# Transposing quantised weights by DMA instead of by TensorE and ScalarE, in an attention and feed-forward kernel

**Trace summary.** One profiled execution on the slowest core, in us unless ns is written; L12 is line 12 of the kernel. 1 busy time (PEld: TensorE's weight loads), 2 busy tenths in 40 slices (PEclk: granted clock), 3 DMA queues, 4 the chain that ended last, 5 costly groups with the idle time before them and its releaser, 6 DMA issues.

```text
span 512.2 us, 7864 instructions
## 1 busy us (share of the span) xinstructions
PE 479.9 (94%) x2282; PEld 284.4 (56%) x2282; DVE 331.1 (65%) x522; ACT 233.8 (46%) x332; POOL 242.0 (47%) x197
## 2 busy tenths in 40 slices
PE   6998898999898779899999999999999999999997
PEld 3564555555443334388544458854445884444685
DVE  5999999999889988942277871147776104555311
ACT  3978687789867467532244430024443002333100
POOL 5656565588336656742256652026556102544300
PEclk9999999999999999899999999999999999999999
DMA  7344444441212112001000000100000010000011
GB/s 186 98 96 94 102 82 104 84 96 27 41 23 41 20 20 41 0 14 45 25 0 0 0 0 22 41 20 0 0 0 0 20 41 22 0 0 0 0 42 41
DMA packets 12432, 19.08 MB, mean 37 GB/s; under 512 B 1152, under 2 KB 5248, under 8 KB 12416
## 3 DMA queue, kind: packets, MB, share of 16 engines
q0 software_dynamic: 5504, 6.29, 8.5%
q1 hardware_dynamic: 6912, 12.59, 7.7%
HBM read 20.97 MB, written 4.19 MB: 49 GB/s over the span
## 4 chain that ended last, share of the span: by engine, by line
PE 57%; DVE 20%; issue 14%; ACT 4%; DMA 2%; POOL 1%; DVEq 0%; ACTq 0%; SPq 0%; POOLq 0%
PE pair L843 32%; PE acc L864 23%; DVE w_q L527 4%; DVE w_q L522 4%; DVE w_q L531 3%; ACT half_b L351 2%; DVE w_q L539 2%; DMA X<-x 1%; DVE w_sum L502 1%; DVE X L496 1%; DVE w_q L535 1%; PE x_bank L789 1%; DVE h L678 1%; ACT scale_b L353 1%; DVE normed L491 1%
## 5 line engine op out<-in xcount | busy, mean ns | idle before, releaser
L843 PE MATMUL pair<-x2T,WT 128*128 128x512 f16 (+1 forms) x1024 | 227.0, 383 | 0.0
L843 PEld LDWEIGHTS pair<-x2T,WT 128*128 x1024 | 100.1, 99 | 119.7 <-issue 4.7
L295 POOL TENSOR_TENSOR sq_acc<-sq_acc,silu 128x512 f32<-128x512 f32 x64 | 99.7, 1558 | 127.8 <-ACT silu L437 127.8
L864 PE MATMUL acc<-WpT,h_hi 128*128 128x512 f32 x256 | 101.2, 395 | 0.0
L864 PE MATMUL acc<-WpT,h_lo 128*128 128x512 f32 x256 | 99.8, 390 | 0.0
L678 DVE TENSOR_TENSOR h<-silu,pair 128x512 f32<-128x512 f32 x64 | 43.9, 685 | 53.6 <-PE pair L843 48.0
L437 ACT ACTIVATE silu<-h 128x512 f32<-128x512 f32 x64 | 40.2, 628 | 83.7 <-DVE h L678 83.7
L422 ACT ACTIVATE silu<-pair 128x512 f32<-128x512 f32 x64 | 37.8, 591 | 76.4 <-PE pair L843 76.4
L779 PE MATMUL acc<-scores,VT 128*128 128x512 f32 x128 | 58.6, 601 | 8.8 <-DVE X L496 8.8
L721 DVE SCALAR_TENSOR_TENSOR X<-acc,inv_rms,X 128x512 f32<-128x512 f32 (+1 forms) x16 | 12.0, 750 | 71.8 <-PE acc L864 66.8
L864 PEld LDWEIGHTS acc<-WpT,h_hi 128*128 128x128 f32 x256 | 48.1, 188 | 10.0
(11 more groups left out here) (75 smaller groups left out, 549.8 us busy)
## 6 DMA issues: line engine op xcount, KB each, us to landing
X<-x SPq DMA_DIRECT2D x16, 256.0 KB, 2.9
C<-ctx SPq DMA_DIRECT2D x16, 256.0 KB, 2.6
w_in<-w_gate_up POOLq DMA_DIRECT2D x16, 256.0 KB, 3.9
out<-X SPq DMA_DIRECT2D x16, 256.0 KB, 2.0
w_in<-w_proj POOLq DMA_DIRECT2D x8, 256.0 KB, 4.0
```

The costliest lines, as they stand in the source:

```text
L295: nc.gpsimd.tensor_tensor(sq_acc[:, :], sq_acc[:, :], silu[cc % 2][:, :], ALU.add).then_inc(acc_ready, 1)
L843: last = nc.tensor.matmul(pair[p][:, side, :], w[:, k * P:(k + 1) * P], rows, start=(k == 0 and part == 0), stop=(k == KD - 1 and part == 1))
L864: last = nc.tensor.matmul(acc[u % 2][:, :], rows[:, c, u * P:(u + 1) * P], WpT[:, c, :], start=(c == 0 and part == 0), stop=(c == HC - 1 a ...
```

**Starting point.**

| what | value |
|---|---|
| time, median of 3 runs | 514.05 us (513.53 to 514.06) |
| span of the profiled execution | 512.2 us |
| PE, DVE, ACT, POOL busy | 479.9, 331.1, 233.8, 242.0 us |
| chain that ended last, by engine | PE 57%, DVE 20%, issue 14%, ACT 4%, DMA 2% |
| L771 PE, transposes of weights, x192 | 15.2 us busy |
| DMA over the span | 19.08 MB, mean 37 GB/s |

**Task.**

```python
def ternary_quant(w_fp32, g=GROUP_SIZE):
    w = w_fp32.astype(jnp.bfloat16)
    w_g = w.reshape(-1, g)
    scale = jnp.clip(jnp.mean(jnp.abs(w_g), axis=-1, keepdims=True), 1e-08, None)
    q = jnp.clip(jnp.round(w_g / scale), -1, 1)
    w_hat = (q * scale).reshape(w.shape)
    return w + jax.lax.stop_gradient(w_hat - w)

# attention, with Q = layernorm(x), K = V = ctx
x1 = x + einsum('bvn,bnm->bvm', V, sigmoid(einsum('bdn,bdm->bnm', Q, K) / sqrt(128)))
# feed-forward on layernorm(x1)
gate, up = split(einsum('bsd,hd->bsh', layernorm(x1), ternary_quant(w_gate_up)))
h = silu(gate) * up
out = x1 + einsum('bsh,dh->bsd', rms_norm(h), ternary_quant(w_proj))
```

**Change tried.** Each quantised piece is transposed by one DMA from `w_q` in SBUF to SBUF, issued by SyncE: pieces of `w_gate_up` go straight into `WT`, pieces of `w_proj` into `wp_t`, two buffers in the half of `x2T` that the first block leaves unused, from which ScalarE copies them into `WpT`. SyncE's loop now holds, in program order, a load, a transpose, a load, a transpose. TensorE's transposes of weights and ScalarE's copies into `WT` are gone, and so is the bf16 identity. `ss_bank` has a PSUM tile of its own. The waits of VectorE (`q_mask`), ScalarE and TensorE on the transposes are now on the DMA's semaphores, one for each buffer of `w_q`. In TensorE's first block the loop over four groups is written out.

```diff
+        wp_t = [x2T[:, TPB + i, :].bitcast(BF16).rearrange("p (c r) -> p c r", r=P) for i in range(2)]
...
+            def turn_gu(n, p):
+                sp.wait_ge(w_quant, n + 1)
+                dst = WT[:, 2 * n:2 * n + 2, :] if isinstance(n, int) else WT[:, bass.ds(n * 2, 2), :]
+                sp.dma_start_transpose(dst.rearrange("p a (k r) -> p (a k) r", r=P),
+                                       w_q[p][:, :]).then_inc(w_turned[p], 16)
+            def turn_proj(m):
+                sp.wait_ge(w_quant, GU_STEPS + m + 1)
+                wait(sp, wp_ready, m - 1)
+                sp.dma_start_transpose(wp_t[m % 2][:, :, :], w_q[m % 2][:, :]).then_inc(w_turned[m % 2], 16)
             load(0, 0)
             load(1, 1)
-            with sp.Fori(1, B // 2) as i:
-                for p in range(2):
-                    load(i * 2 + p, p)
+            load(2, 0)
+            load(3, 1)
+            turn_gu(0, 0)
+            with sp.Fori(2, B // 2) as i:
+                load(i * 2, 0)
+                turn_gu(i * 2 - 3, 1)
+                load(i * 2 + 1, 1)
+                turn_gu(i * 2 - 2, 0)
+            for n in range(GU_STEPS - 3, GU_STEPS):
+                turn_gu(n, n % 2)
+            for m in range(WP_STEPS):
+                turn_proj(m)
...
-            def wt_out(n):
-                act.wait_ge(wt_done, n + 1)
-                nc.scalar.activation(dst.rearrange("p a n -> p (a n)"), w_bank[:, :], ACT.Copy).then_inc(wt_ready, 1)
...
             def wp_out(j, f):
-                act.wait_ge(wt_done, j * 2 + (GU_STEPS + f + 1))
+                act.wait_ge(w_turned[f], j * 16 + 16 * (GU_STEPS // 2 + 1))
                 dst = WpT[:, CPS * f:CPS * (f + 1), bass.ds(j * P, P)]
-                nc.scalar.activation(dst, w_bank[:, :].rearrange("p (c d) -> p c d", d=P), ACT.Copy).then_inc(wt_ready, 1)
+                nc.scalar.activation(dst, wp_t[f][:, :, :], ACT.Copy).then_inc(wp_ready, 1)
...
-            def q_mask(n, p):
-                wait(dve, wt_done, n - 1)
+            def q_mask(n, p, turned):
+                wait(dve, w_turned[p], turned)
...
-            def transpose_w(n, p):
-                pe.wait_ge(w_quant, n + 1)
-                wait(pe, wt_ready, n)
-                for k in range(CPS):
-                    last = nc.tensor.transpose(w_bank[:, k * P:(k + 1) * P], w_q[p][:, k * P:(k + 1) * P], identb[:, :])
-                last.then_inc(wt_done, 1)
...
                 if first:
-                    pe.wait_ge(wt_ready, STEPS - 1)
+                    for j in range(NJ - 1):
+                        gate_up(j)
+                    pe.wait_ge(w_turned[1], 16 * (GU_STEPS // 2))
+                    gate_up(NJ - 1)
+                    pe.wait_ge(wp_ready, WP_STEPS - 1)
...
-                        if first and u == 0 and c == HC // 4:
-                            transpose_w(STEPS - 1, 1)
                         if first and u == 0 and c == HC // 2:
-                            pe.wait_ge(wt_ready, STEPS)
+                            pe.wait_ge(wp_ready, WP_STEPS)
```

More of the change, by code:

```diff
@@ L89, in xattn_ffn @@
         ident16 = sb("ident16", [P, P], F16)
-        identb = sb("identb", [P, P], BF16)
         ones = sb("ones", [P, 1], F32)
+        wp_t = [x2T[:, TPB + i, :].bitcast(BF16).rearrange("p (c r) -> p c r", r=P) for i in range(2)]
         sigmoid_table = sb("sigmoid_table", [P, 1], F32)
@@ L128, in xattn_ffn @@
         acc = [psum(f"acc{i}", [P, D], F32) for i in range(2)]
-        w_bank = psum("w_bank", [P, 2 * D], BF16)
+        ss_bank = psum("ss_bank", [P, TPB], F32)
         x_bank = psum("x_bank", [P, 2 * D], F16)
         attn_out, vt_bank = acc
-        ss_bank = w_bank[:, 0:2 * TPB].bitcast(F32)
         x_in = [sem(f"x_in{i}") for i in range(2)]
@@ L146, in xattn_ffn @@
             sem("wsum_ready"), sem("wscale_ready"), sem("wabs_ready"), sem("wb_ready"), sem("w_step"), sem("w_quant"))
-        wt_done, wt_ready = sem("wt_done"), sem("wt_ready")
+        w_turned = [sem(f"w_turned{i}") for i in range(2)]
+        wp_ready = sem("wp_ready")
         s_stats2, var2_ready, rstd2_ready, x2_ready = sem("s_stats2"), sem("var2_ready"), sem("rstd2_ready"), sem("x2_ready")
@@ L354, in spread_scales @@
                                      ACT.Copy).then_inc(wb_ready, 1)
-            def wt_out(n):
-                act.wait_ge(wt_done, n + 1)
-                dst = WT[:, bass.ds(n * 2, 2), :] if not isinstance(n, int) else WT[:, 2 * n:2 * n + 2, :]
-                nc.scalar.activation(dst.rearrange("p a n -> p (a n)"), w_bank[:, :], ACT.Copy).then_inc(wt_ready, 1)
             def x2_high(t, rows, parts, buffers=1):
@@ L393, in slot @@
                                          scale=float(S) ** -0.5).then_inc(sig_ready, 1)
-                if not isinstance(b, int) or b >= 2:
-                    wt_out(b - 2)
                 if ln2_slot(b - 2) and b < LAST:
@@ L407, in _ @@
             xt_out(TPB - 1, TPB - 1)
-            wt_out(LAST - 1)
             def ffn_block(b, at_next):
@@ L427, in chunks @@
                                 wp_out(j, 0)
-                            elif isinstance(j, int) and j == 0:
-                                wt_out(GU_STEPS - 1)
-                            else:
+                            elif not isinstance(j, int) or j > 0:
                                 wp_out(j - 1, 1)
@@ L580, in _ @@
             nc.vector.tensor_copy(ident16[:, :], ident[:, :]).then_inc(idents_cast, 1)
-            nc.vector.tensor_copy(identb[:, :], ident[:, :]).then_inc(idents_cast, 1)
             ln1_apply(0, 0)
@@ L599, in slot @@
                 if step:
-                    q_mask(b - 1, 1 - p)
+                    q_mask(b - 1, 1 - p, 16 * (half - 1 + p))
                 ahead = not isinstance(b, int) or b + 2 <= LAST
@@ L647, in _ @@
             n = GU_STEPS - 1
-            q_mask(n, 1)
+            q_mask(n, 1, 16 * (n // 2))
             q_hat(n, 1)
@@ L690, in chunks @@
                         if first and p == 0:
-                            q_mask(n, f)
+                            q_mask(n, f, j * 16 + 16 * (GU_STEPS // 2))
                             q_hat(n, f)
@@ L714, in ffn_block @@
                 dve.wait_ge(ss_done, b + 1)
-                nc.vector.tensor_scalar(mean_sq[:, :], ss_bank, 1.0 / H, RMS_EPS * X_SCALE ** 2,
+                nc.vector.tensor_scalar(mean_sq[:, :], ss_bank[:, :], 1.0 / H, RMS_EPS * X_SCALE ** 2,
                                         ALU.mult, ALU.add).then_inc(ms_ready, 1)
@@ L797, in slot @@
                     transpose_x2(b - 2 - LN2_AT, x2_parts_early[(b - 2 - LN2_AT) % 2])
-                if not isinstance(b, int) or b >= 2:
-                    transpose_w(b - 2, p)
                 attend(b - 1, 1 - p)
@@ L813, in _ @@
             qk_first()
-            pe.wait_ge(idents_cast, 2)
+            pe.wait_ge(idents_cast, 1)
             for b in range(1, 4):
@@ L823, in _ @@
             attend(LAST, 1)
-            transpose_w(LAST - 1, 0)
             def ffn_block(b, at):
@@ L829, in ffn_block, with gate_up @@
                 last_block = isinstance(b, int) and b == BLOCKS - 1
-                with pe.Fori(0, NJ) as j:
+                def gate_up(j):
                     pe.wait_ge(xt_ready, b * TPB + TPB)
@@ L846, in ffn_block @@
                             last.then_inc(done, 1)
-                        if first and cc in (0, 2):
-                            transpose_w(j * 2 + (GU_STEPS - 1 + cc // 2), 1 - cc // 2)
                         if cc == PER_J - 1 and not first and not last_block:
@@ L852, in ffn_block @@
                 if first:
-                    pe.wait_ge(wt_ready, STEPS - 1)
+                    for j in range(NJ - 1):
[3 more added lines that the diff above has]
+                    pe.wait_ge(wp_ready, WP_STEPS - 1)
+                else:
+                    with pe.Fori(0, NJ) as j:
+                        gate_up(j)
                 for u in range(TPB):
@@ L881, in ffn_block @@
                         transpose_x2(TPB + u, x2_parts)
-            pe.wait_ge(wt_ready, GU_STEPS - 2)
+            pe.wait_ge(w_turned[0], 16 * (GU_STEPS // 2))
+            pe.wait_ge(w_turned[1], 16 * (GU_STEPS // 2 - 1))
             ffn_block(0, 0)
```

**Estimate beforehand.** VectorE was taken to set the pace in the attention stage, at 8.47 us a slot. Sum: 514 + 33 (stalls) + 3 (first block and projection) = 550 us, range 518 to 602.

**After the run.** Run time went up by 9.0%.

The changed kernel takes 559.93 us (median of 4 runs, 557.92 to 561.54) against 513.79 us before: a ratio of 1.090, 95% interval 1.087 to 1.093. The profiled execution spans 559.0 us against 512.2.

The account below looks back on a forecast made before the run.

Parts of the forecast that it names:

- TensorE's transposes and ScalarE's copies stand beside the path, so removing them brings almost nothing: Attention stage: transposes (0.62 us a piece) and copies (1.03 us) lie off VectorE's path; removal gains almost nothing.
- The load of X stands behind the transpose and comes late; VectorE stalls: Attention stage: X's load, before issued freely, now waits for the previous slot's `q_sign`; VectorE stalls 2.8 us.
- The transpose holds the queue for 2.4 us; X arrives 5.1 us after `q_sign`; the stall is 2.8 us: Attention stage: transpose estimated at a plain landing, 2.4 us; X arrives after 5.1 us, so VectorE stalls 2.8 us.
- Twelve stalls cost 33 us: Attention stage: twelve loads (batches 4 to 15) stall VectorE, 33 us; 91 us if a transpose takes three landings.
- The hand-offs at the first block and the projection cost some 3 us: One DMA at the projection's last piece and one where the first block begins cost some 3 us together.

**Why the prediction was right, and where it missed.**

The kernel became slower mainly because the change put each load of X and ctx behind a transpose in SyncE's program order, and the transpose waits for the end of a quantisation step. With the loads alone put ahead again, all transposes still done by DMA, the time fell from 559.93 to 533.70 us: 26 of the 46 us. The rest is the transposes' traffic and its hand-offs: putting `w_proj` back on TensorE took the time to 526.29 us, and making the remaining transposes, with the loads behind them, wait for the raw piece's load to 519.18 us. With the order of the change kept and plain copies in the place of the transposes of `w_gate_up`, which leave the pieces untransposed, it was 541.40 us. Four to five us of the 46 (ratio 1.009) remain. These parts were undone one after the other, so each is its worth with the earlier ones gone.

- *TensorE's transposes and ScalarE's copies stand beside the path, so removing them brings almost nothing.* Shown. With the loads ahead, each transpose behind the raw piece's load, and `w_proj` on TensorE, both engines are rid of that work in the attention stage and the DMA delays nothing there; a slot takes 8.22 us, as in the kernel before (94.72 - 86.50 = 8.22).
- *The load of X stands behind the transpose and comes late; VectorE stalls.* Shown: 53.2 us of idle time before the statistics of X in the changed kernel, 3.4 us with the loads ahead, about as much as in the kernel before (3.2).
- *The transpose holds the queue for 2.4 us; X arrives 5.1 us after `q_sign`; the stall is 2.8 us.* This term was too small, and the part of it that failed is the landing of X. The queue was held for less than that: X was issued 1.95 us after the end of `q_sign` (the quantisation's last step), 1.23 us of it the transpose's issue. But X landed 4.8 us after its issue began, where the prediction had 0.34 + 2.4 us, so that it arrived 6.75 us after `q_sign`, and the stall was 4.3 us in that slot and 4.2 in the mean. The 2.4 us was a median over loads of X and stores of the output; loads of X alone landed after 2.9 us, counted from the start of the issue, so the 0.34 was in it already. The rest is company: three or four transfers of 256 KB start at once behind `q_sign`. With plain copies in the transposes' place the idle time was still 39.4 us in all, and in the slots where X landed in 3 us or less VectorE idled 1.7 to 1.9 us. So the late start costs that much by itself, the burst of plain transfers takes it to about 3.2 us, and the transposing to 4.2.
- *Twelve stalls cost 33 us.* The attention stage lost 36.5 us, 35.1 of them in the twelve slots, but not by that account. The twelve stalls added up to 50.7 us, and some 16 us of it did not reach the end: two quantisation steps of VectorE took 16.3 us there in place of 32.9, as GpSimd had finished its work beside them during the stall. That 33 us came so near is luck: a stall 1.4 us too small and a recovery of 1.4 us a slot that was not foreseen cancel. And with the order mended the stage still ended 9.7 us late, from a cause that the prediction did not name: the transpose and the next raw piece of weight are released by the same `q_sign`, and run together the raw piece landed after 5.6 us in the median instead of 3.9.
- *The hand-offs at the first block and the projection cost some 3 us.* This step failed: from the end of the attention stage to the end of the kernel it was 10.3 us. The prediction priced the last piece and the block's start, which cost 3.5 and 1.6 us, and left out the pieces between, which cost 5.2: from the first to the last `q_sign` of `w_proj` it took 70.8 us against 65.6. There the raw pieces of `w_proj` landed after 5.1 us instead of 4.0 and their loads are 22% of the chain; ScalarE's waits for the transposes, 15.8 us in all, are on it only at the last piece. With `w_proj` on TensorE again that stretch took 65.7 us. Behind the last piece about half of the 3.5 us is TensorE's clock, to which the prediction gave nothing: after idling 3.1 us for that piece, 16 matmuls of the projection took 5.54 us at a granted clock of 0.70, against an estimated 3.7 us (16 of the 24 that took 5.53 us at 1.00 before).

So the forecast of 550 us came near 559.93 us with the main cause named, while the stall was undersized, its partial recovery and the collision with the raw pieces were not seen, and the first block was underpriced; the number is better than the sum behind it.

**What to carry to other kernels.**

A queue that is fed in program order passes every wait on to what stands behind it: before a DMA with a late wait is put among prefetches, look how long ahead of its use each of them was issued, and put the prefetch first. When one event releases several transfers, look for them landing late together (here a raw piece after 5.6 us in place of 3.9); the one that the next step needs should go first, and the others can wait for its landing. And work taken from engines that are not on the chain is worth nothing there: 1.03 us of ScalarE and 0.62 us of TensorE a slot left the slot at 8.22 us.

**What the runs showed of the hardware.**

- A transposing transfer of 128 x 1024 bf16 within SBUF took 1.23 us to issue on SyncE (a plain load 0.34, a plain copy within SBUF 0.49). Kept apart from the raw pieces' loads it landed 3.0 us after the start of its issue, which is 1.8 us after the issue's end; the plain copy landed after 2.3 us, also 1.8 us after its issue, though it ran beside a raw piece's load. In the same place in the order, the changed kernel's, the transposing one landed after 4.9 us. The Trainium skill, Advanced Engine Details and Errata, section X-Bar Transpose (TRN2), says that "TRN2 transpose DMAs are as fast as regular DMAs"; here that agrees for the transfer kept apart (1.8 us each), and not for its issue (1.23 against 0.49 us) or for its landing beside other loads (4.9 against 2.3 us), where the measurement decides.
- A load of 256 KB by GpSimd's queue landed after 5.0 to 5.3 us beside one transposing transfer, and after 3.9 to 4.0 us beside one plain copy of the same bytes, as in the kernel before (3.9). A transposing transfer shows as 1056 packets on the hardware queue and the plain copy as 144 (32256 packets with 24 transposes, 6912 without, 17664 with 16 of them as copies); that the packets are what slows the load beside them is not shown.
- VectorE's 128 x 1024 bf16 tensor-tensor step took 1.16 us beside GpSimd's 128 x 512 subtraction and 0.68 us without it, so a stall that lets GpSimd finish first gives some of itself back (16.6 of 50.7 us over the twelve slots).
- TensorE's granted clock, 1.00 in the attention stage before, was 0.88 in that of the changed kernel (the mean of stretches at 1.00 and at 0.50, that is 2.4 and 1.2 GHz), where TensorE idled 36.5 us in all for VectorE's residual before attention's second product, against 8.8 before. The mean of one of those matmuls rose from 601 to 740 ns. They are not among the chain's main lines; but with the order mended, the traffic kept apart and `w_proj` on TensorE, the 24 matmuls of the projection behind the last piece, which are on the chain, took 7.15 us at a granted clock of 0.88 against 5.53 at 1.00 before.
